# A graph-network layer on one core: three of 25 gathered tiles of a chunk replaced by addressed reads on VectorE and ScalarE and row transfers from SyncE

**Trace summary.** One profiled execution on the slowest core, in us unless ns is written; L12 is line 12 of the kernel. 1 busy time (PEld: TensorE's weight loads), 2 busy tenths in 40 slices (PEclk: granted clock), 3 DMA queues, 4 the chain that ended last, 5 costly groups with the idle time before them and its releaser, 6 DMA issues.

```text
span 3925.3 us, 49055 instructions
## 1 busy us (share of the span) xinstructions
PE 2294.0 (58%) x13733; PEld 2220.8 (57%) x13733; DVE 1136.9 (29%) x3460; ACT 698.7 (18%) x1852; POOL 2949.6 (75%) x3133
## 2 busy tenths in 40 slices
PE   5856555555565555555555556555555555555555
PEld 5855555555555555555555555555555555555554
DVE  6422222222222222222322222222222222222222
ACT  5211111111111111111111111111111111111111
POOL 7777777777777777777777777777777777777775
PEclk8555555555555555555555555555555555555555
DMA  6332222232222223222222322222232222223222
GB/s 162 69 58 54 54 54 54 54 61 57 54 54 54 54 54 61 56 54 54 54 54 54 62 56 54 54 54 54 54 62 55 54 54 54 54 54 62 56 54 42
DMA packets 172671, 228.08 MB, mean 58 GB/s; under 512 B 112523, under 2 KB 112523, under 8 KB 164526
## 3 DMA queue, kind: packets, MB, share of 16 engines
q0 software_dynamic: 100000, 102.60, 14.4%
q1 hardware_dynamic: 58596, 121.06, 14.3%
q10 hardware_dynamic: 14058, 4.23, 0.9%
HBM read 218.05 MB, written 9.60 MB: 58 GB/s over the span
## 4 chain that ended last, share of the span: by engine, by line
POOL 72%; issue 24%; PE 1%; POOLq 1%; ACT 0%; DVE 0%; DMA 0%; DVEq 0%; ACTq 0%
POOL G L371 71%; POOL raw L371 1%; POOLq L393 1%; PE ps L901 0%; POOLq L394 0%; PE ps L888 0%; PE ps L855 0%; POOLq L401 0%; ACT acc L464 0%; DMA raw<-x,idx 0%; PE ps L866 0%; DVE raw L622 0%; ACT x_sb L538 0%; DMA G<-message_table,idx 0%; DMA idx<-src_t 0%
## 5 line engine op out<-in xcount | busy, mean ns | idle before, releaser
L371 POOL DMA_INDIRECT G<-message_table,idx x3075 | 2901.3, 944 | 937.2 <-issue 936.9
L901 PE MATMUL ps<-W_edge,ea 65*128 65x64 f32 x6250 | 1456.0, 420 | 1186.5 <-DMA ea<-edge_t 1185.6
L901 PEld LDWEIGHTS ps<-W_edge,ea 65*128 65x128 f32 x6250 | 1396.5, 331 | 1208.5 <-issue 1207.9
L888 PE MATMUL ps<-hot,S 128*65 128x32 f32 x6250 | 796.7, 295 | 379.7 <-DVE S L706 379.0
L888 PEld LDWEIGHTS ps<-hot,S 128*65 128x65 f32 x6250 | 751.3, 230 | 424.7 <-DVE S L706 424.5
L501 ACT ACTIVATE E<-Z,ln_alpha 128x320 f32<-128x320 f32 x625 | 350.8, 561 | 3175.0 <-DVE Z L704 3175.0
L704 DVE TENSOR_TENSOR Z<-G,ps 128x320 f32<-128x320 f32 x615 | 299.9, 488 | 1844.6 <-DMA G<-message_table,idx 1063.4
L706 DVE SCALAR_TENSOR_TENSOR S<-E,ps 128x320 f32<-128x320 f32 x625 | 304.9, 488 | 607.0 <-ACT ps L502 607.0
L502 ACT ACTIVATE ps<-Z 128x320 f32<-128x320 f32 x625 | 263.1, 421 | 0.0
L697 DVE TENSOR_TENSOR hot<-ps,dstl 128x160 f32<-128x160 f32 x625 | 201.2, 322 | 29.5 <-issue 25.5
L689 DVE TENSOR_TENSOR acc<-acc,ps 65x32 f32 x625 | 114.8, 184 | 227.5 <-issue 225.8
(11 more groups left out here) (88 smaller groups left out, 515.0 us busy)
## 6 DMA issues: line engine op xcount, KB each, us to landing
ea<-edge_t SPq DMA_DIRECT2D x125, 800.0 KB, 6.6
G<-message_table,idx POOLq DMA_INDIRECT x3075, 2.4
hx<-normed SPq DMA_DIRECT2D x125, 25.0 KB
hx<-x SPq DMA_DIRECT2D x125, 25.0 KB
out<-o_st ACTq DMA_DIRECT2D x125, 25.0 KB
idx<-src_t SPq DMA_DIRECT2D x125, 12.5 KB, 1.8
dstl<-dst_t SPq DMA_DIRECT2D x1, 1562.5 KB, 13.9
x_sb<-x SPq DMA_DIRECT2D x2, 672.0 KB
```

Of the source, the lines that this page charges most:

```text
L371: pool.indirect_dma_start(dst_rows, None, table, bass.IndirectOffsetOnAxis(idx[par][:, tile:tile + 1], 0)).then_inc(signal, 16)
L888: last = mm(agg_ps((par + q + 1) % 2), S[:, pq, t, :], hot[:, pq, t, :], start=(t == 0), stop=(t == GT - 1))
L901: last = mm(z_ps(slot)[:, t * D:(t + 1) * D], ea[par][0:D + 1, e0:e0 + TILE], W_edge[:, :], start=True, stop=True)
```

**Starting point.**

| quantity | value |
|---|---|
| median of 3 runs | 3929.06 us (3926.49 to 3929.23) |
| the profiled execution's own time | 3927.14 us |
| its span in the trace | 3925.3 us |
| GpSimd (POOL) busy | 2949.6 us (75%) |
| TensorE (PE) busy | 2294.0 us (58%) |
| VectorE (DVE) busy | 1136.9 us (29%) |
| ScalarE (ACT) busy | 698.7 us (18%) |
| granted TensorE clock, mean | 0.508 of full speed |

**Computes.**

```python
h = jnp.maximum(_layernorm(x), 0.0)
out = jnp.concatenate([h[src], edge_attr], axis=1)
out = selu(out @ W1a + b1a) @ W1b + b1b
summed = segment_sum(out, dst); counts = segment_sum(ones, dst)
mean = summed / jnp.maximum(counts, 1.0)[:, None]
y = jnp.concatenate([h, mean, u[0]], axis=1)
x = x + selu(y @ W2a + b2a) @ W2b + b2b
```

**Change tried.** In chunks 2 to 124 the tiles (2,4), (3,4) and (4,4) (group, tile) are no longer gathered. The table is also kept in SBUF (`pairs`): two nodes share a column, each with 64 partitions, so 6250 columns. For 144 of the 384 edges VectorE copies the pair's column into PSUM with a `tensor_reduce` over one element; for 192 ScalarE does it with a copy. Both read the column's address from a list into a register. These fills are spread over the five groups of the chunk before. Then VectorE multiplies each column by a mask that is zero in the half that isn't wanted (`cols`), and one more matmul for each of the three tiles, by the weights stacked twice (`W_dup`), adds the product to the tile's sum in PSUM. `pairs` accordingly holds the transposed h, and not the product. The last 48 edges are fetched by SyncE into `G` with one DMA of 256 bytes each; elsewhere the three tiles of `G` stay zero. The lists of addresses and masks are made at the start from `src` and written to HBM; SyncE loads those of each chunk, and its loads come in another order. The window addresses are read eight to a chunk. The sum of a group has one PSUM buffer, where it had two.

```diff
+LEFT_TILES = ((2, 4), (3, 4), (4, 4))
+LEFT = len(LEFT_TILES) * TILE
+ROWS = 48
+ROWS_AT = LEFT - ROWS
+DVE_COLS = range(0, 144)
+ACT_COLS = range(144, ROWS_AT)
+DVE_TURNS = (28, 28, 32, 28, 28)
+ACT_TURNS = (40, 36, 40, 36, 40)
...
+        def held_at(address, start, n, size=1):
+
+            index = (address - start).with_bounds(min_val=0, max_val=4 * (n - size), guaranteed_mod_val=0, out_of_modulus=4)
+            return bass.ds(index // 4, size)
...
+        def pair_cols(k, t0, nt):
+            first = (sum(LN_TILES[:k]) + t0) // 2
+            return pairs[:, :].rearrange("q (p t) -> q t p", t=NT // 2)[:, first:first + nt // 2, :]
...
+            def load_lists(c, par):
+                sp.dma_start(pair[par][:, :], pair_dram[bass.ds(c, 1), :]).then_inc(list_in[par], 16)
+                for j in range(2):
+                    sp.dma_start(half[j * D:(j + 1) * D, par, 0:ROWS_AT],
+                                 half_dram[j, bass.ds(c, 1), 0:ROWS_AT].broadcast_to((D, ROWS_AT))
+                                 ).then_inc(list_in[par], 16)
+
+            def load_row_list(c, par):
+                sp.dma_start(row[par][:, :], src_left[bass.ds(c, 1), ROWS_AT:ROWS_AT + ROWS]).then_inc(row_list_in[par], 16)
+
+            def fetch_rows(par):
+                s = par * CG + LEFT_TILES[-1][0]
+                t = LEFT_TILES[-1][1]
+                for r0 in range(0, ROWS, 16):
+                    _, listed = nc.values_load_multi_w_load_instructions(
+                        row[par][0:1, r0:r0 + 16], [mybir.EngineType.SP], min_val=0, max_val=NODES - 1,
+                        skip_runtime_bounds_check_because="src holds rows of x")
+                    for r, value in enumerate(listed):
+                        e = TILE - ROWS + r0 + r
+                        sp.dma_start(G[e:e + 1, s, t * D:(t + 1) * D], P_dram[bass.ds(value, 1), :]
+                                     ).then_inc(row_in[par], 16)
...
-            def step(c, par, n, waits=True, next_idx=True):
-
-                if next_idx:
-                    if waits:
-
-                        sp.wait_ge(g_in[(1 - par) * CG + CG - 1], n * (16 * GT))
-                    load_idx(c + 1, 1 - par)
+            def step(c, par, n, lists, waits=True, next_idx=True, next_lists=True, next_rows=True):
                 sp.wait_ge(z_ok, (c - 1) * CG)
                 load_edges(c, par)
                 if waits:
                     sp.wait_ge(nd.o, c - 2)
                 load_nodes(c - 2, par, hx_in[par])
+                if next_lists:
+                    if waits:
+                        sp.wait_ge(cols_ok, c - 2)
+                        sp.sem_inc(rows_step, 1)
+                    load_lists(c + 1, 1 - par)
+                if next_idx:
+                    if waits:
+                        sp.wait_ge(g_in[(1 - par) * CG + CG - 1], n * (16 * LAST_GATHERS))
+                        sp.sem_inc(rows_step, 1)
+                    load_idx(c + 1, 1 - par)
+                sp.wait_ge(row_list_in[par], lists * 16)
+                sp.sem_inc(rows_step, 1)
+                if waits:
+                    sp.wait_ge(zg_ok, c * CG + (LEFT_TILES[-1][0] + 1 - RING))
+                    sp.sem_inc(rows_step, 1)
+                fetch_rows(par)
+                if next_rows:
+                    load_row_list(c + 2, par)
...
-                        gather(G[:, s, t * D:(t + 1) * D], P_dram, par, q * GT + t, g_in[s])
+                        if (q, t) not in LEFT_TILES:
+                            gather(G[:, s, t * D:(t + 1) * D], P_dram, par, q * GT + t, g_in[s])
...
+                to = hT[:, n % 2, 0:used] if gathered else pair_cols(k, t0, nt)
+                held = ps[:, n % 2, 0:used]
+                nc.scalar.copy(to, held if gathered else held.rearrange("q (t p) -> q t p", p=rows)).then_inc(hT_ok, 1)
...
+
+            def fill(par, q):
+                at = sum(ACT_TURNS[:q])
+                for e0, n in runs(ACT_COLS[at:at + ACT_TURNS[q]]):
+                    _, listed = nc.values_load_multi_w_load_instructions(
+                        pair[par][0:1, e0:e0 + n], [mybir.EngineType.Activation], min_val=PAIRS_AT,
+                        max_val=PAIRS_AT + 2 * NODES - 4, skip_runtime_bounds_check_because="made from src, which holds rows of x")
+                    for e, value in zip(range(e0, e0 + n), listed):
+                        k = e - ACT_COLS[0]
+                        last = nc.scalar.copy(act_ps[:, k:k + 1], pairs[:, held_at(value, PAIRS_AT, NODES // 2)])
+                if q == CG - 1:
+                    last.then_inc(act_filled, 1)
+
...
                 act.wait_ge(zg_ok, c * CG + (q + 1))
                 if not (first and q < 2):
                     act.wait_ge(s_ok, c * CG + (q - 1))
+                if fills and q == 0:
+                    act.wait_ge(list_in[1 - par], 48 if isinstance(c, int) else (turn[0] + (1 + par)) * 48)
+                    if not (isinstance(c, int) and c < RAW):
+                        act.wait_ge(cols_ok, c - 1)
                 nc.scalar.activation(E[:, slot, :], Z[:, slot, :], ACT.Exp, bias=ln_alpha[:, :])
                 nc.scalar.activation(relu_ps(slot), Z[:, slot, :], ACT.Relu).then_inc(er_ok, 1)
+                if fills:
+                    fill(1 - par, q)
 
...
+            def pairs_and_halves():
+
+                dve.wait_ge(left_in, 16)
+                link(nc.vector.tensor_scalar(whole, left, 0.5, -0.25, ALU.mult, ALU.add))
+                link(nc.vector.tensor_scalar(whole, whole, ROUND, None, ALU.add))
+                link(nc.vector.tensor_scalar(whole, whole, -ROUND, None, ALU.add))
+                nc.vector.tensor_scalar(pair_of, whole, 4.0, float(PAIRS_AT), ALU.mult, ALU.add)
+                link(nc.vector.scalar_tensor_tensor(out=odd, in0=whole, scalar=-2.0, in1=left, op0=ALU.mult, op1=ALU.add))
+                nc.vector.tensor_scalar(even, odd, -1.0, 1.0, ALU.mult, ALU.add).then_inc(left_ok, 1)
...
+            def load_windows(c):
+
+                _, windows[0] = nc.values_load_multi_w_load_instructions(
+                    window_at[:, bass.ds(c * 8, 8)], [mybir.EngineType.DVE], min_val=ACC_AT, max_val=ACC_AT + 4 * (NODES - 1),
+                    skip_runtime_bounds_check_because="made from dst, which holds rows of x")
+
+            def fill(par, q):
+                at = sum(DVE_TURNS[:q])
+                for e0, n in runs(DVE_COLS[at:at + DVE_TURNS[q]]):
+                    _, listed = nc.values_load_multi_w_load_instructions(
+                        pair[par][0:1, e0:e0 + n], [mybir.EngineType.DVE], min_val=PAIRS_AT,
+                        max_val=PAIRS_AT + 2 * NODES - 4, skip_runtime_bounds_check_because="made from src, which holds rows of x")
+                    for e, value in zip(range(e0, e0 + n), listed):
+                        k = e - DVE_COLS[0]
+                        last = nc.vector.tensor_reduce(out=dve_ps[:, k:k + 1], in_=pairs[:, held_at(value, PAIRS_AT, NODES // 2)],
+                                                       op=ALU.add, axis=AX.X)
+                if q == CG - 1:
+                    last.then_inc(dve_filled, 1)
+
+            def choose_halves(c, par):
+
+                dve.wait_ge(dve_filled, c - 1)
+                at = slice(DVE_COLS[0], DVE_COLS[-1] + 1)
+                nc.vector.tensor_tensor(cols[:, par, at], dve_ps, half[:, par, at], ALU.mult)
+                dve.wait_ge(act_filled, c - 1)
+                at = slice(ACT_COLS[0], ACT_COLS[-1] + 1)
+                nc.vector.tensor_tensor(cols[:, par, at], act_ps, half[:, par, at], ALU.mult).then_inc(cols_ok, 1)
+
+            def add_window(g, at):
+
                 dve.wait_ge(agg_ok, g + 1)
-                window = acc[0:D + 1, bass.ds(base, WIN)]
-                nc.vector.tensor_tensor(window, window, agg_ps(par), ALU.add).then_inc(acc_ok, 1)
-
-            def combine(c, par, q, first=False):
+                window = acc[0:D + 1, held_at(at, ACC_AT, ACC_COLS, WIN)]
+                nc.vector.tensor_tensor(window, window, agg_ps, ALU.add).then_inc(acc_ok, 1)
...
-            def combine(c, par, q, first=False):
...
+            def combine(c, par, q, first=False, fills=True):
...
-                    dve.wait_ge(g_in[par * CG + q], gathers(c, par) * (16 * GT))
+                    dve.wait_ge(g_in[par * CG + q], gathers(c, par) * (16 * GATHERS[q]))
+                    if q == LEFT_TILES[-1][0]:
+                        dve.wait_ge(row_in[par], gathers(c, par) * (16 * ROWS))
                 dve.wait_ge(z_ok, c * CG + (q + 1))
+                if fills and q == 0:
+                    dve.wait_ge(list_in[1 - par], 48 if isinstance(c, int) else (turn[0] + (1 + par)) * 48)
                 nc.vector.tensor_tensor(Z[:, slot, :], rows, z_ps(slot), ALU.add).then_inc(zg_ok, 1)
+                if q == 0 and not (isinstance(c, int) and c < RAW):
+                    choose_halves(c, par)
+                    if fills:
+                        dve.wait_ge(cols_ok, c - 1)
```

(212 more changed lines are left out.)

**Estimate beforehand.** The prediction took GpSimd's gathers to bound the kernel: 3929 us less 461 for 369 gathers gives a floor of 3468, plus about 25 for set-up and partial waits, so likeliest 3495 us, range 3455 to 3680.

**Effect.** New time over old: 1.7768, so slower.

The changed kernel takes 6976.17 us (median of 3 runs, 6975.78 to 6991.14) against 3929.06 us before: a ratio of 1.7768, 95% interval 1.7743 to 1.7793. It is slower by 3047 us, or by 3047 / 123 = 24.8 us in each chunk that was changed.

A forecast was written before the change was run, and what follows sets the result against it.

The forecast's parts named there:

- the term for the address reads: Reading column addresses into registers on VectorE and ScalarE: has some 4 to 9 and 3 to 10 us a chunk.
- The columns: One-column VectorE reduces and ScalarE copies: 0.06 to 0.10 us each, 9 to 14 us for 144 and 12 to 19 for 192.
- The strongest rival: Address reads not hidden, 0.17 us a column on ScalarE: 38 us a chunk, about 4800 us; slower in all had 0.15.
- SyncE was undersized: SyncE's 48 row transfers at 0.39 us take 19 us, with other loads about 22, and have a chunk's time.
- GpSimd as the bound: GpSimd's gather line stays the bound, or is overtaken slightly; the period falls from 31.2 to 27.5 us a chunk.
- the gathers taken away: 3 of 25 gathers leave each of 123 chunks: 369 x 1.25 = 461 us off GpSimd's chain.

**Why the prediction was wrong.**

The forecast was 3495 us, in a range of 3455 to 3680, with 0.83 for faster; the kernel took 6976 us.

**The main cause** is the read of the column addresses into registers. ScalarE stood idle for 3679 us of the 6976 ahead of its column copies, and these reads fill that time. ScalarE reads 192 of them for a chunk, in runs of 24, 16 and 12, and in one chunk a read took 5.17, 3.44 and 2.61 us in the mean: 5 x 5.17 + 3 x 3.44 + 2 x 2.61 = 41 us. VectorE reads 144, in runs of 24, 4 and 8: 5 x 5.37 + 4 x 0.96 + 1.84 = 33 us. The list lay 8 bytes off a 16-byte line. Moved by two columns of SBUF (8 bytes), onto the line, with nothing else changed, 24 addresses took 1.5 to 1.7 us, and the kernel 3830 us instead of 6976. Moved by one column, which leaves it off the line, it stayed at 6979 us.

**The step that failed** is the term for the address reads. The prediction subtracted all other work of VectorE and ScalarE from GpSimd's 27.5 us a chunk and said that the reads "therefore have some 4 to 9 and 3 to 10 us". That is what would have been allowed, and no price. The reads took 33 and 41 us. A price stood in the trace of the kernel before: VectorE read one window address for each group, by a `TENSOR_LOAD` of 0.30 us, seen only as 0.34 us of "issue" ahead of the window's addition. At that price 192 reads are 58 us, and at a quarter of it, if four come with one read, 14 us: the one above the whole chunk of 31 us, the other above the room that was allowed. No figure that this row supports would have left GpSimd as the safe bound.

The Trainium skill, "Runtime: NRT & Kernel Launch", section "Instruction fetch mechanics", puts a `TENSOR_LOAD` at about 200 ns for each register, even in bulk. The trace agrees for the list off the line (0.22 us). For a list on the line it does not: 1.6 / 24 = 0.07 us for each, and there the measurement decides.

The Trainium skill, "SBUF — State Buffer", section "Door 1: The DMA port swizzle (why `[64,N]` ≈ `[32,N]`)", states that SBUF has cachelines of 16 bytes, and that an access that crosses to a new one pays a penalty. The four words to a read of 0.30 us fit such a line. A list off the line costs 0.22 us for each word, with its start 8 or 12 bytes past the line; how such a read is split up the runs don't show.

**The columns were estimated well.** 24 copies of one column took 2.29 us with a last one of 0.15, so ScalarE starts one every 0.093 us; VectorE starts a reduce every 0.061 us. The prediction had 0.06 to 0.10.

**The strongest rival was named and too small.** The outcome that the prediction held against its own forecast had reads that are not hidden and 0.17 us for a column on ScalarE, for 4800 us. Copy and read together took 0.093 + 0.22 = 0.31 us, less what the reads overlap with the copies ahead of them: 41 + 17.9 of copies + 5.6 of the rest = 65 us, and a chunk took 31.2 + 24.8 = 56 us. With ScalarE's reads cut to one address for each run, and VectorE's left, the kernel took 5869 us; with both cut, 3838 us. So ScalarE set the end and VectorE stood close behind; cutting ScalarE's reads alone won 1107 us, cutting both 3138.

**SyncE was undersized too**, which the main cause hid. The prediction gave it about 22 us a chunk. With the list on the line the chain is SyncE's (the page of that kernel):

```profile
SPq 68%; issue 28%; PE 1%; ACT 1%; DVE 1%; DMA 1%; DVEq 0%; ACTq 0%
```

Its timeline shows one chunk of the queue:

```profile
2004.05 0.51 SPq L347 DMA_DIRECT2D ea<-edge_t  x1
...
2006.08 1.17 SPq L357 DMA_DIRECT2D x_sb<-half_of  x2
2007.59 0.37 SPq L344 DMA_DIRECT2D idx<-src_t  x1
2009.52 22.82 SPq L373 DMA_DIRECT2D G<-message_table  x48
2032.55 0.22 SPq L362 DMA_DIRECT2D row<-src_left  x1
2035.95 0.53 SPq L347 DMA_DIRECT2D ea<-edge_t  x1
```

48 rows take 22.8 us: two reads of the row list, of 1.23 us each, and (22.82 - 2 x 1.23) / 48 = 0.42 us for a row, where 0.39 was forecast; a third read, of 1.13 us, stands ahead. These three reads, 3.6 us, had no term in the forecast's sum. The other loads take the 4.2 us from 2004.05 to the row list's first read, and 3.4 us pass between the row list's load and the next chunk's, 2.7 of them "issue" that comes once in two chunks. From this `ea` to the next are 31.9 us, and over four chunks a mean of (2125.47 - 2004.05) / 4 = 30.4 us, above GpSimd's 27.5. With 16 rows instead of 48 that kernel took 3655 us instead of 3830. So the forecast of GpSimd as the bound would have missed even with a well-placed list, by the price of a queue that was thought to have a chunk's time to spare.

**What held:** the gathers taken away did leave GpSimd's work as computed (2706 of 943 ns), and the columns were sized right.

**What to carry to other kernels.**

A read of addresses from SBUF into registers is an instruction of the engine's queue. The work behind it waits for it, as the gap of 5.56 us ahead of 24 reduces shows, and the busy time does not count it: look for its row and take its duration before any plan of many addresses. Put the list on a 16-byte line and read several at once (one value took 0.30 us, four 0.34); one constant of the layout made 3830 us out of 6976 here. A budget that is left over when all else is subtracted is no estimate: where a term has no row, the range has to hold what the nearest row allows.

**What was not expected of the hardware.**

- A register list that begins 8 or 12 bytes past a 16-byte line cost 0.22 us for each value; on the line four values came in some 0.30 us (24 in 1.5 to 1.7 us).
- The page's instruction queue moved 8.22 MB after, against 0.08 MB before. This suggests that the loop's code, which has grown by hundreds of instructions per engine, is loaded again at each turn; that was not tried by itself. It was the same 8.22 MB at 3830 us, so it is not what made the kernel slow.
- Once in every two chunks, a turn of the loop, SyncE's queue stood for 2.6 to 2.7 us of "issue" ahead of the edge load, with the list on the line, and VectorE's for 3.4 to 3.5 us with 16 rows as well. Whether that is the code's loading was not tried.
